# Batching the feature-map work of a linear-attention tile: all minima and maxima first, then the exponentials, then the sums

### What does this kernel compute?

```python
def _phi(x):
    return jax.nn.elu(x) + 1.0        # = min-part exp(min(x,0)) + max(x,0)
q = _phi(jnp.einsum('btd,dh->bth', x, W_q))      # T=4096, D=1024, H=64
k = _phi(jnp.einsum('btd,dh->bth', x, W_k))
v = jnp.einsum('btd,dh->bth', x, W_v)
def step(carry, inp):
    S, z = carry
    S = S + k_t[:, :, None] * v_t[:, None, :]
    z = z + k_t
    o_t = jnp.einsum('bij,bj->bi', S, q_t)
    denom = jnp.maximum(jnp.sum(z * q_t, axis=-1, keepdims=True), 1e-06)
    return ((S, z), o_t / denom)
...
x = x + _layernorm(_L0_attn_ref(_layernorm(x), W_q, W_k, W_v, W_o))
x = x + _layernorm(_L0_ffn_ref(_layernorm(x), ...))    # 16 experts and a shared one
```

### Which lines change?

The three calls of `phi` in `a1_tile` are written out and regrouped. The two copies of v now come first, then the three pairs of minimum and maximum, then the three exponentials, then the three sums. Each of the three maps has its own part of the scratch tile `s_ph`, which grows from 384 to 832 columns, and the product in `a2_chunk` has one too. The token that the next tile's matmuls wait for is now all five results in place of the last one.

```diff
-    s_ph = esA.enter_context(st("s_ph", [128, 3 * 128], F32))
+    s_ph = esA.enter_context(st("s_ph", [128, 832], F32))
...
-                af = (tfm, g_qkv) if (fi == 0 and k == 0) else ()
+                af = (tfm,) + g_qkv if (fi == 0 and k == 0) else ()
...
-        tok_qf[i] = phi(p_qkv[0:64, 0:128], s_qf[0:64, i * 128:(i + 1) * 128],
-                        128, (tmm,), np_=64)
-        tok_qt[i] = phi(p_qkv[:, 256:320], s_qt[:, i * H:(i + 1) * H],
-                        64, (tok_qf[i],))
-        tok_kt[i] = phi(p_qkv[:, 320:384], s_kt[:, i * H:(i + 1) * H],
-                        64, (tok_qt[i],))
         tok_vf[i] = kb.op("V", lambda v, i=i: v.tensor_copy(
             out=s_vf[0:64, i * 128:(i + 1) * 128], in_=p_qkv[0:64, 128:256]),
             after=(tmm,), inc=chV)
         tok_vt[i] = kb.op("V", lambda v, i=i: v.tensor_copy(
             out=s_vt[:, i * H:(i + 1) * H], in_=p_qkv[:, 384:448]),
             after=(tmm,), inc=chV)
-        g_qkv = tok_vt[i]
+        specs = [
+            (p_qkv[0:64, 0:128], s_qf[0:64, i * 128:(i + 1) * 128], 128, 64, 0),
+            (p_qkv[:, 256:320], s_qt[:, i * H:(i + 1) * H], 64, 128, 384),
+            (p_qkv[:, 320:384], s_kt[:, i * H:(i + 1) * H], 64, 128, 576),
+        ]
+        tas, tcs, tbs, tds = [], [], [], []
+        for src, _, w, np_, base in specs:
+            tas.append(kb.op("V", lambda v, src=src, w=w, np_=np_, base=base:
+                             v.tensor_scalar(
+                out=s_ph[0:np_, base:base + w], in0=src, scalar1=0.0,
+                scalar2=None, op0=ALU.min), after=(tmm,), inc=chV))
+            tcs.append(kb.op("V", lambda v, src=src, w=w, np_=np_, base=base:
+                             v.tensor_scalar(
+                out=s_ph[0:np_, base + 2 * w:base + 3 * w], in0=src,
+                scalar1=0.0, scalar2=None, op0=ALU.max), after=(tmm,),
+                inc=chV))
+        for j, (_, _, w, np_, base) in enumerate(specs):
+            tbs.append(kb.op("S", lambda s, w=w, np_=np_, base=base:
+                             s.activation(
+                out=s_ph[0:np_, base + w:base + 2 * w],
+                in_=s_ph[0:np_, base:base + w], func=AF.Exp),
+                after=(tas[j],), inc=chS))
+        for j, (_, dst, w, np_, base) in enumerate(specs):
+            tds.append(kb.op("V", lambda v, dst=dst, w=w, np_=np_, base=base:
+                             v.tensor_tensor(
+                out=dst, in0=s_ph[0:np_, base + w:base + 2 * w],
+                in1=s_ph[0:np_, base + 2 * w:base + 3 * w],
+                op=ALU.add), after=(tbs[j], tcs[j]), inc=chV))
+        tok_qf[i], tok_qt[i], tok_kt[i] = tds
+        g_qkv = (tok_vf[i], tok_vt[i], tok_qf[i], tok_qt[i], tok_kt[i])
...
         td1 = kb.op("V", lambda v, c=c: v.tensor_tensor(
-            out=s_ph[:, 0:H], in0=p_zc[:, :], in1=s_qt[:, c * H:(c + 1) * H],
+            out=s_ph[:, 768:832], in0=p_zc[:, :],
+            in1=s_qt[:, c * H:(c + 1) * H],
             op=ALU.mult), after=(tz2, tok_qt[c]), inc=chV)
```

More of the change, by code:

```diff
@@ L368, in ln_stats, with phi @@
         return C(cb + 6), C(cb + 7), (t7, t8)
-    def phi(src_ap, dst_ap, w, after, np_=128):
+    def phi(src_ap, dst_ap, w, after, np_=128, base=0):
         ta = kb.op("V", lambda v: v.tensor_scalar(
-            out=s_ph[0:np_, 0:w], in0=src_ap, scalar1=0.0, scalar2=None,
-            op0=ALU.min), after=after, inc=chV)
+            out=s_ph[0:np_, base:base + w], in0=src_ap, scalar1=0.0,
+            scalar2=None, op0=ALU.min), after=after, inc=chV)
         tb = kb.op("S", lambda s: s.activation(
-            out=s_ph[0:np_, 128:128 + w], in_=s_ph[0:np_, 0:w], func=AF.Exp),
+            out=s_ph[0:np_, base + w:base + 2 * w],
+            in_=s_ph[0:np_, base:base + w], func=AF.Exp),
             after=(ta,), inc=chS)
         tc = kb.op("V", lambda v: v.tensor_scalar(
-            out=s_ph[0:np_, 256:256 + w], in0=src_ap, scalar1=0.0,
-            scalar2=None, op0=ALU.max), after=after, inc=chV)
+            out=s_ph[0:np_, base + 2 * w:base + 3 * w], in0=src_ap,
+            scalar1=0.0, scalar2=None, op0=ALU.max), after=after, inc=chV)
         td = kb.op("V", lambda v: v.tensor_tensor(
-            out=dst_ap, in0=s_ph[0:np_, 128:128 + w],
-            in1=s_ph[0:np_, 256:256 + w],
+            out=dst_ap, in0=s_ph[0:np_, base + w:base + 2 * w],
+            in1=s_ph[0:np_, base + 2 * w:base + 3 * w],
             op=ALU.add), after=(tb, tc), inc=chV)
@@ L396, in build_nc @@
     g_trA = None
-    g_qkv = None
+    g_qkv = ()
     tok_qf = [None] * NT
@@ L523, in a2_chunk @@
         td2 = kb.op("V", lambda v, cb=cbase: v.tensor_reduce(
-            out=C(cb), in_=s_ph[:, 0:H], axis=AX.X, op=ALU.add),
+            out=C(cb), in_=s_ph[:, 768:832], axis=AX.X, op=ALU.add),
             after=(td1,), inc=chV)
```

### Where does the old version spend its time?

One profiled execution on the slowest core, in us unless ns is written; L12 is line 12 of the kernel. 1 busy time (PEld: TensorE's weight loads), 2 busy tenths in 40 slices (PEclk: granted clock), 3 DMA queues, 4 the chain that ended last, 5 costly groups with the idle time before them and its releaser, 6 DMA issues.

```text
span 7602.4 us, 86213 instructions; the slowest of 8 cores (7555.2 to 7602.4 us)
## 1 busy us (share of the span) xinstructions
PE 4661.4 (61%) x27904; PEld 2824.6 (37%) x27904; DVE 3671.7 (48%) x8672; ACT 3454.1 (45%) x6173; POOL 42.1 (1%) x39
## 2 busy tenths in 40 slices
PE   0003333223877787788778672787778777877772
PEld 0002222223544454454445351454445445444451
DVE  0003334443555555555555434555555555555534
ACT  0002222332556556655655434555655565565534
POOL 0000000000000000000000000000000000000000
PEclk9995555555887888788888776888788888887786
DMA  9991101112111211111111102211121111111102
GB/s 111 110 105 37 31 28 57 58 58 93 52 41 44 67 52 41 54 60 49 41 60 33 55 15 99 77 52 41 44 67 52 41 58 56 49 41 44 60 17 86
DMA packets 355251, 424.53 MB, mean 56 GB/s; under 512 B 46306, under 2 KB 325602, under 8 KB 348658
## 3 DMA queue, kind: packets, MB, share of 16 engines
q1 hardware_dynamic: 349714, 357.44, 14.9%
q0 software_dynamic: 5088, 61.58, 7.4%
HBM read 438.62 MB, written 103.00 MB: 71 GB/s over the span
## 4 chain that ended last, share of the span: by engine, by line
ACT 32%; PE 30%; DVE 16%; issue 9%; another core or an unknown queue 7%; DMA 3%; DVEq 1%; ACTq 1%; SPq 0%
ACT s_sqs L988 8%; ACT s_sqs L1013 8%; ACT s_y L1046 8%; PE psA L855 5%; PE psB L855 5%; PE psB L866 5%; PE psA L866 4%; PE p_s1C L855 2%; DMA s_x<-x2sp 2%; PE p_s3C L866 2%; DVE s_c L334 2%; DVE s_c L1036 2%; PE p_gate L709 2%; ACT s_c L1027 2%
## 5 line engine op out<-in xcount | busy, mean ns | idle before, releaser
L960 PE MATMUL psB<-s_we,s_sf 128*128 128x512 bf16 (+1 forms) x2048 | 679.6, 491 | 305.9 <-DVE s_w L1001 305.9
L960 PE MATMUL psA<-s_we,s_sf 128*128 128x512 bf16 (+1 forms) x2048 | 693.2, 499 | 281.0 <-DVE s_w L1001 259.7
L1046 ACT ACTIVATE s_y<-s_w,s_c 128x1024 f32<-128x1024 f32 x544 | 624.5, 1148 | 356.1 <-DVE s_c L1036 353.0
L883 ACT ACTIVATE s_a<-s_s1f,s_beb 128x256 bf16<-128x256 f32 x1152 | 490.8, 496 | 540.7 <-DVE s_s1f L877 539.6
L855 PE MATMUL psA<-s_xtb,s_we 128*128 128x256 bf16 x4096 | 550.5, 301 | 228.7 <-DMA s_xtb<-xtsp 170.9
L904 ACT ACTIVATE s_sq<-s_sf 128x1024 bf16<-128x1024 bf16 (+1 forms) x272 | 301.0, 1107 | 773.1 <-DVE s_sf L899 755.9
L866 PE MATMUL psA<-s_xtb,s_we 128*128 128x256 bf16 x4096 | 535.5, 296 | 164.7 <-DVE s_w L1001 164.7
L988 ACT ACTIVATE s_sqs<-s_b 128x1023 bf16<-128x1023 bf16 x544 | 575.4, 1058 | 100.1 <-DVE s_b L985 98.8
L1013 ACT ACTIVATE s_sqs<-s_w 128x1023 bf16<-128x1023 f32 x544 | 566.8, 1042 | 0.5
L855 PEld LDWEIGHTS psA<-s_xtb,s_we 128*128 128x128 bf16 x4096 | 430.6, 108 | 358.9 <-issue 273.9
L866 PEld LDWEIGHTS psA<-s_xtb,s_we 128*128 128x128 bf16 x4096 | 432.4, 106 | 251.7 <-issue 172.2
(11 more groups left out here) (169 smaller groups left out, 6507.6 us busy)
## 6 DMA issues: line engine op xcount, KB each, us to landing
s_xtb<-xtsp SPq DMA_DIRECT2D x272, 512.0 KB, 3.9
s_we<-wec SPq DMA_DIRECT2D x32, 3326.8 KB, 13.1
wec<-wexp POOLq DMA_DIRECT2D x16, 3326.8 KB, 264.5
s_x<-x SPq DMA_DIRECT2D x64, 512.0 KB, 4.1
x2sp<-s_x SPq DMA_DIRECT2D x32, 512.0 KB, 2.6
s_x<-x2sp SPq DMA_DIRECT2D x32, 512.0 KB, 4.2
out<-s_x SPq DMA_DIRECT2D x32, 512.0 KB, 2.9
s_we<-wshc SPq DMA_DIRECT2D x2, 6397.8 KB, 22.6
```

What stands on the lines that cost most here:

```text
L883: s.activation(out=s_a[:, it * GRP:(it + 1) * GRP], in_=s_s1f[:, (it - it0) * GRP:(it - it0 + 1) * GRP], func=AF.Silu, bias=bsl[:, it:it + ...
L960: wnh=wnh, pob=pob: t.matmul(pob(nh * 512, nh * 512 + wnh), s_sf[:, sfo + kt * GRP + tt * 128: sfo + kt * GRP + tt * 128 + 128], wsl[:, w2 ...
L1046: s.activation(out=ysl, in_=zsl, func=AF.Identity, scale=rcol),
```

### What were the times without the change?

| | before |
|---|---|
| median of 3 runs | 7601.0 us |
| the profiled execution's own time | 7604.0 us |
| its span (slowest core; all cores 7555.2 to 7602.4) | 7602.4 us |
| mean granted TensorE clock, lowest and highest core | 0.773 and 0.796 |
| busy share TensorE / VectorE / ScalarE | 61% / 48% / 45% |
| first and last start of the `p_qkv` matmuls | 584.3 and 1118.3 us |

### What was expected?

The prediction took one serial chain through the engines, passing VectorE's feature-map block, to bound the attention tiles. Taking 1.5 us from each of 32 tiles, 49 us in all, off the starting time gave 7552 us, range 7515 to 7595.

### Did it help?

The kernel now needs 1.0% less time.

| | before | after |
|---|---|---|
| median of the executions that can be compared | 7580.0 us (12) | 7521.8 us (5) |
| ratio of these executions, measured together | | 0.9897, interval 0.9849 to 0.9944 |
| median span of the die that finished first | 7563.1 us (25 executions) | 7509.2 us (14 executions) |
| q matmuls, first to last weight load, core 4 | 530.2 us | 478.0 us |

The kernel is 1.0% faster, between 0.6% and 1.5%. In many executions of either kernel (13 of 25 before, 9 of 14 after) one die is granted a lower TensorE clock and ends 1% or more later; the comparisons leave those out, and since the profile of the kernel after is one of them (its dies ended at 7612.5 and 7509.2 us), it is read on core 4, of the other die, wherever the end matters.

A forecast was written before the change was run, and what follows sets the result against it.

The forecast's parts named there:

- What bounds the tile: In the 32 attention tiles no engine is full; one serial chain through the engines, including VectorE's feature-map block, bounds them.
- The size: In VectorE's feature-map block, two of three ScalarE round trips leave the chain: 1.5 us a tile, 49 us over 32 tiles.
- the last map's round trip: In the new block, third minimum starts at 1.02 us, its sum 0.38 + 0.48 us later, at 1.88 us.
- The gain reaches the end: After the attention, experts are untouched and each core works alone, so the whole 49 us should reach the end.
- The forecast of 7552 us: Whole kernel: 7552 us after 49 us (0.65%) less; chance 0.93 of a change within 2%.
- The clock: In the attention tiles, TensorE at 2.4 GHz instead of 1.2 could save another 80 us; taken as unlikely.
- The other side that was named: In the experts, met at another moment, a lower clock (twice a 0.02 difference worth about 45 us) would give 7640 us.

### Why was the prediction right?

**The main cause.** Before the change, VectorE made each feature map's minimum and maximum and then stood still until ScalarE had returned the exponential, three times a tile: 1.16 us of idle time, and further time lost because operations that wait for each other cannot overlap. With all minima and maxima ahead of all sums, that block fell from 3.54 to 1.87 us. VectorE's queue is on the serial chain of the tile, so each of the 32 tiles became about 1.7 us shorter, and the attention 52 us (530.2 to 478.0 us on core 4). With the three maps put one after the other again, each waiting for the sum of the one ahead, and every other part of the change kept, the block was 3.54 us and the tiles took 531.6 us. With two of the three grouped they were 2.68 and 505.4 us. How much of it is the order alone and how much the dropped wait for the sum ahead (at most 0.39 us a tile by the starts) was not separated.

**What bounds the tile: right.** The prediction said that no engine is full and that one chain through the engines sets the tile, with VectorE's block on it. An extra VectorE operation that holds the queue for 1.13 us made each tile 1.16 us longer; some 1.9 us of extra ScalarE work made it 0.04 us longer ((479.1 - 478.0) / 31).

**The size: right, a little small.** The prediction gave 1.5 us a tile and 49 us in all; measured were 1.67 us in the block and 52 to 53 us. The mis-sized term is the last map's round trip, for which it used the latencies of the 128-wide map (0.38 us from minimum to exponential, 0.48 us to the sum). The maps that end the block are 64 wide, and in the kernel before they show 0.32 us (810.09 to 810.41) and 0.43 us (to 810.84). With these the third sum would have been put at 1.77 us after the first copy in place of 1.88; it was at 1.72 us. The prediction took two of the three round trips out of the chain, and that is what happened: the third is still there, from the last minimum to the last sum, but other operations fill all of it but about 0.13 us.

**The gain reaches the end: right.** On an undisturbed core the experts took 5179.6 us after and 5179.1 us before. The die that finished first gained 54 us over many executions (7563.1 to 7509.2), about what the tiles gained. The ratio of the slowest cores, 0.9897, has 78 us in the middle, but its interval is 43 to 115 us (of 7600 us, which is 7521.8 / 0.9897) and holds the 52; that the slowest core gained more is not shown. That the time ended inside the stated range of 7515 to 7595 us says little by itself: the 7580.0 us of the unchanged kernel lie in it too.

**The forecast of 7552 us was 30 us too high, most of it in the starting point.** It subtracted 49 us from 7601.0 us. In the profile of that level die 0 ended 36 us after die 1 (7596.7 and 7560.4 us), and twelve later comparable executions of the same kernel have a median of 7580.0 us. From there the gain is 58 us, and 21 of the 30 us lie in the start. Against the executions that the ratio was taken from, near 7600 us, all of it would lie in the gain instead; the 54 us of the die that finished first speak for the former, but nothing settles it. The range of 7515 to 7595 us held the 7521.8 us.

**The clock: no effect, as thought likely.** TensorE was granted 0.53 in the stretch where it had been granted 0.50, and the median q and v matmuls lasted 314 and 242 ns as before. The other side that was named, 7640 us through a lower clock in the experts, was not seen on the die that finished first (7509.2 us). Its price was read too neatly: clocks and spans did not go together so closely before. Core 5 had the highest mean clock, 0.796, and ended at 7565.9 us, core 7 with 0.790 at 7555.2 us.

**What stays open.** In three of the variants the die that finished first gained 3 to 9 us less than the tiles did: 17 of 25 to 26 us with two maps grouped, 11 of 16 to 17 us with the VectorE operation added, 48 of 51 to 52 us with the ScalarE operations. The expert part varies by about as much between single profiles (core 4: 5179.1 us before, 5169.9 us with the maps one after the other again, 5174.6 us with the VectorE operation), and no run isolates it.

### What carries over to other kernels?

Where small maps cross from one engine to another and back, emit the first halves of all of them, then the middle, then the last halves: the latency of the crossing is paid once and mostly filled with other work, and no operation has to go. Each map needs scratch of its own for that, or the second would overwrite the first. Sum the new order by start-to-start distances of rows of the same width, dependent and independent pairs apart; here such a sum gave the block of the half-regrouped kernel as 2.68 us, and it took 2.68 us. Price it by the time for which it holds the engine on the chain: 1.13 us more on VectorE cost 1.16 us a tile, 1.9 us more on ScalarE 0.04 us.

### What was not expected of the hardware?

The granted clock in the trace did not always tell how fast TensorE ran in this stage. On core 5 of the kernel before, two windows (us, then busy us and count of TensorE, weight loads, VectorE, ScalarE and GpSimd, then granted clock, DMA share, GB/s):

```profile
650.00:750.00 100.00, 32.88 (x321) 25.75 (x320) 38.62 (x161) 24.01 (x54) 0.00 (x0) 1.00 0.09 27
900.00:1000.00 100.00, 33.74 (x330) 26.93 (x330) 37.24 (x152) 23.90 (x54) 0.00 (x0) 0.50 0.10 32
```

and the same 64-column matmuls in each of them (ns min/median/max):

```profile
L448 PE MATMUL p_qkv<-s_wvb,s_lnf x48: 242/242/242, 651.0 to 737.2; 128*128 128x64 bf16 x48
```

```profile
L448 PE MATMUL p_qkv<-s_wvb,s_lnf x48: 242/242/242, 908.9 to 995.6; 128*128 128x64 bf16 x48
```

At a recorded 1.00 (2.4 GHz) and 0.50 (1.2 GHz) a matmul lasts 242 ns alike, and the tile rate is the same. The core's attention took as long as that of cores recorded near 0.5 throughout (0.52 on core 1): 531.7 us from 582.6 to 1114.3, against 531.6 us on core 1.

Elsewhere the record and the durations do go together. On core 4 of the same profile the recorded clock rises from 0.50 just before 648 us, and the same matmuls get shorter with it:

```profile
648.00:648.50 0.50, 0.50 (x15) 0.45 (x12) 0.00 (x0) 0.00 (x0) 0.00 (x0) 0.82 0.00 0
```

```profile
L448 PE MATMUL p_qkv<-s_wvb,s_lnf x8: 193/193/232, 648.1 to 648.3; 128*128 128x64 bf16 x8
```

So a matmul of this shape lasts 193 ns when the clock is up and 242 ns at 1.2 GHz, and by that measure core 5 ran at 1.2 GHz while its record said 1.00; why the record was wrong there, no run tells. The Trainium skill, "TensorE: Matmul & The Clock Gate", section "Seeing it yourself", warns that the clock gate's trace events have been observed to be unreliable on this chip, and the trace agrees: 242 ns under both records.
